# The first column of x laid out by TensorE, four-head attention in chunks of 4,4,4,4,4,3,3 with its scaling on other engines, and every engine loop written out

## The edit

The column of x is loaded with one row of it to a partition, on ScalarE's queue; PE multiplies each column of it, broadcast, with the identity, and ScalarE copies the result into x0row. Attention is written out in chunks of 4, 4, 4, 4, 4, 3 and 3 tiles; DVE scales head 0 of h in one instruction and ScalarE the other heads. All other loops (layer 0, the projections, layer 3) are written out without a change of their bodies; in_pairs, in_fours and skewed now call the body for every t.

```diff
+SIZE1 = [4, 4, 4, 4, 4, 3, 3]
+AT1 = [sum(SIZE1[:c]) for c in range(len(SIZE1))]
-def in_pairs(eng, n, body):
-    body(0, 0)
-    body(1, 1)
-    last = n - 2 + n % 2 if n % 2 == 0 else n - 1
-    with eng.Fori(2, last - 1, 2) as t:
-        body(t, 0)
-        body(t + 1, 1)
-    for t in range(last, n):
+def in_pairs(n, body):
+    for t in range(n):
         body(t, t % 2)
...
 # weights stage, SyncE
-                for t0 in range(0, NP, NP // 2):
-                    n = min(NP // 2, N - t0)
-                    sp.dma_start(scr["x0"][t0:t0 + n], w["x"][t0:t0 + n, 0:1].rearrange("a b -> (a b)")).then_inc(x0_stored, 16)
             first.load(sp)
-            sp.wait_ge(x0_stored, 2 * 16)
-            sp.dma_start(first.x0row[:, 0:N], scr["x0"][0:N].partition_broadcast(P)).then_inc(first.x0_in, 16)
...
+        @block.scalar
+        def _(act):
+            tail = (T - 1) * P
+            x0_in = w["x"][0:tail, 0:1].rearrange("(t p) a -> p (t a)", p=P)
+                act.dma_start(x0col[:, 0:T - 1], x0_in).then_inc(x0col_in, 16)
+                act.wait_ge(x0col_zero, 1)
+                for lo, hi in ((0, SPLIT), (SPLIT, TAIL)):
+                    act.dma_start(x0col[lo:hi, T - 1:T], w["x"][tail + lo:tail + hi, 0:1]).then_inc(x0col_in, 16)
+            for c in range(NCH):
+                w0 = chunk_tiles(c) * P
+                act.wait_ge(x0_done, c + 1)
+                nc.scalar.copy(first.x0row[:, c * CW:c * CW + w0], px0[c % 2][:, 0:w0]).then_inc(first.x0_in, 1)
...
+            def x0_rows():                       # TensorE, between the folds and the other transposes
+                pe.wait_ge(x0col_in, 3 * 16)
+                for c in range(NCH):
+                    if c >= 2:
+                        pe.wait_ge(first.x0_in, c - 1)
+                    for i in range(chunk_tiles(c)):
+                        t = c * CT + i
+                        last = nc.tensor.matmul(px0[c % 2][:, i * P:(i + 1) * P], x0col[:, t:t + 1].to_broadcast([P, P]),
+                                                ident[:], start=True, stop=True)
+                    last.then_inc(x0_done, 1)
...
 # four-head attention: the scaling of h
-        def scale(t, b):
-            nc.gpsimd.tensor_tensor(h[:, t, :, :], h[:, t, :, :],
-                                    self.Bj[:, t, :].unsqueeze(2).to_broadcast([P, H, d + 1]),
-                                    ALU.mult).then_inc(self.hB_ready, 1)
-        in_pairs(pool, T, scale)
+    def vector_scale(self, dve):
+        h = self.h
+        self.nc.vector.tensor_tensor(h[:, :, 0, :], h[:, :, 0, :], self.Bj[:, :, 0:1].to_broadcast([P, T, self.d + 1]),
+                                     ALU.mult).then_inc(self.hB0_ready, 1)
+    def scalar_scale(self, act):
+        h = self.h
+        act.wait_ge(self.exps_ready, 3)
+        for head in range(1, self.H):
+            for j in range(T):
+                last = self.nc.scalar.activation(h[:, j, head, :], h[:, j, head, :], ACT.Copy,
+                                                 scale=self.Bj[:, j, head:head + 1])
+            last.then_inc(self.hB_ready, 1)
...
 # four-head attention, VectorE (TensorE, SyncE, GpSimd and ScalarE in the same way)
+            A.vector_scale(dve)
+            for c in range(NCH):
+                w, i0 = SIZE1[c] * P, AT1[c] * P
                 for head in range(H):
                     dve.wait_ge(rho_in[head % 2], 32 * c + 16 * (head // 2) + 16)
-                    def step(j, b):
-                        b = (b + T * head) % W
+                    for j in range(T):
                         n = T * (H * c + head) + j
                         dve.wait_ge(w_free, n + 1)
                         nc.vector.scalar_tensor_tensor(
...
-                    in_fours(dve, T, step)
-            in_pairs(dve, NCH, chunk)
```

More of the change, by code:

```diff
@@ L55, in warm, with in_fours, skewed @@
 def warm(t):
-    return not isinstance(t, int) or t >= 2
-def in_pairs(eng, n, body):
-    body(0, 0)
-    body(1, 1)
-    last = n - 2 + n % 2 if n % 2 == 0 else n - 1
-    with eng.Fori(2, last - 1, 2) as t:
-        body(t, 0)
-        body(t + 1, 1)
-    for t in range(last, n):
-        body(t, t % 2)
[L72 to L80, removed]
-        body(s, s % 4)
[L84 to L92, removed]
+    return t >= 2
+def in_pairs(n, body):
+    for t in range(n):
+        body(t, t % 2)
+def in_fours(n, body):
+    for s in range(n):
+        body(s, s % 4)
+def skewed(body):
+    for j in range(-2, T + 1):
         body(j, j % 2)
 def exists(t):
-    return not isinstance(t, int) or 0 <= t < T
+    return 0 <= t < T
 class Layer0Inputs:
@@ L158, in weights_block @@
         ndiag = sb("ndiag", [P, K, P])
+        x0col = sb("x0col", [P, T])
         ps = [ctx.enter_context(nc.psum_tensor(f"w_ps{i}", [P, D], F32)) for i in range(2)]
+        px0 = [ctx.enter_context(nc.psum_tensor(f"w_px0_{i}", [P, CW], F32)) for i in range(2)]
         loaded, consts, matrix_done, bank_read, chain = (
             sem("loaded"), sem("consts"), sem("matrix_done"), sem("bank_read"), sem("chain"))
-        x0_stored, stored, bcol_in = sem("x0_stored"), first.folds_stored, sem("bcol_in")
+        x0col_zero, x0col_in, x0_done = sem("x0col_zero"), sem("x0col_in"), sem("x0_done")
+        stored, bcol_in = first.folds_stored, sem("bcol_in")
         wide_ready, diag_ready = sem("wide_ready"), sem("diag_ready")
@@ L200, in _ @@
             sp.dma_start(scr["bias"], bias[:]).then_inc(stored, 16)
+        @block.scalar
+        def _(act):
+            tail = (T - 1) * P
+            x0_in = w["x"][0:tail, 0:1].rearrange("(t p) a -> p (t a)", p=P)
+            with nc.allow_non_contiguous_dma("the first column of x, a row of it to a partition"):
+                act.dma_start(x0col[:, 0:T - 1], x0_in).then_inc(x0col_in, 16)
[6 more added lines that the diff above has]
+                nc.scalar.copy(first.x0row[:, c * CW:c * CW + w0], px0[c % 2][:, 0:w0]).then_inc(first.x0_in, 1)
         @block.gpsimd
@@ L344, in body @@
             def body(t, b):
-                edge = isinstance(t, int) and t == T - 1
-                if isinstance(t, int) and t == 0:
+                edge = t == T - 1
+                if t == 0:
                     return
                 for hf in range(2):
-                    if hf == 1 and not (isinstance(t, int) and t < 2):
+                    if hf == 1 and not (t < 2):
                         features(t - 1, 1 - b)
@@ L364, in features @@
                     sp.wait_ge(res_done, t - 1)
-                if isinstance(t, int) and t == T - 1:
+                if t == T - 1:
                     sp.wait_ge(last_pad, 3)
@@ L421, in columns @@
                 for c in (2 * hf, 2 * hf + 1):
-                    if c >= 2 or not (isinstance(t, int) and t == 0):
+                    if c >= 2 or not (t == 0):
                         pe.wait_ge(cols_ready, 4 * t + c - 1)
@@ L430, in transpose0 @@
             def transpose0(t, b):
-                pe.wait_ge(x_in[b], 8 * (t - b) + 16 + (16 if isinstance(t, int) and t == T - 1 else 0))
-                if not (isinstance(t, int) and t == 0):
+                pe.wait_ge(x_in[b], 8 * (t - b) + 16 + (16 if t == T - 1 else 0))
+                if not (t == 0):
                     pe.wait_ge(xT_ready, t)
@@ L481, in convert @@
             def convert(t, b, hf):
-                edge = 16 if isinstance(t, int) and t == T - 1 else 0
+                edge = 16 if t == T - 1 else 0
                 act.wait_ge(rows_in[hf], 16 * t + 16 + edge)
-                if not (isinstance(t, int) and t == 0):
+                if not (t == 0):
                     act.wait_ge(tp_done, 4 * (t - 1) + 2 * (hf + 1))
@@ L497, in columns @@
             def columns(t, hf):
-                if isinstance(t, int) and t == 0 and hf == 0:
+                if t == 0 and hf == 0:
                     act.wait_ge(first.folds_stored, 4 * 16)
@@ L570, in sums @@
                 dve.sem_inc(rows_free[hf], 1)
-                if isinstance(t, int) and t == T - 2:
+                if t == T - 2:
                     dve.wait_ge(conv_done, 2 * t + hf + 1)
@@ L586, in norm @@
             def norm(t, b):
-                first = isinstance(t, int) and t == 0
+                first = t == 0
                 link = Chain(dve, chain, 2, t)
@@ L754, in pool_denominators, with pool_tile @@
         pool.wait_ge(self.rden_ready, c + 1)
-    def pool_tile(self, pool, att, c, i):
+    def pool_tile(self, pool, att, n, i):
         nc, H, d, z, e, rl = self.nc, self.H, self.d, self.z, self.e, self.rl
-        n, b = CT * c + i, i % 2
+        b = n % 2
         x = self.xin[b]
-        if not (isinstance(n, int) and n == 0):
+        if not (n == 0):
             pool.wait_ge(self.tile_done, n)
@@ L780, in pool_tile, with scalar_tile @@
         nc.gpsimd.tensor_tensor(self.rstd[:], self.var[:], self.mhalf[:], ALU.pow).then_inc(self.rstd_ready, 1)
-    def scalar_tile(self, act, c, i):
+    def scalar_tile(self, act, n, i=0):
```

(103 more changed lines are left out.)

75 lines of the change are left out of this document (35 added, 40 removed).

## The computation

```python
# x [3327, 512] f32; adj [3327, 3327] int32, about 0.24% ones
def L0(x, adj, w_self, w_neigh):
    s = adj_f @ x[:, 0]                     # only the first column of x
    s = where(sum(adj, 1) > 0, s, 0)
    return relu(x @ w_self.T + s[:, None] * sum(w_neigh, 1)[None, :])
def L1(x, adj, W, a):                       # 4 heads of 128
    h = (x @ W) by heads
    e = leaky_relu(h @ a1 [:, None] + h @ a2 [None, :], 0.2), masked by adj
    return elu(softmax(e) @ h)
def L2(x, adj, W_lin, attn_w):              # the same with 8 heads of 64, no elu
    ...
def L3(x, adj, ...):
    agg = mask @ x / max(deg, 1)
    return relu(concat(x @ W_self + b_self, agg @ W_nb + b_nb) @ W_comb + b_comb)
x = layernorm(x + L0(x)); x = layernorm(x + L1(x)); x = layernorm(x + L2(x)); x = layernorm(x + L3(x))
```

## Baseline

| stretch of the span, us | PE busy | DVE busy | ACT busy | POOL busy | granted PE clock | DMA share |
|---|---|---|---|---|---|---|
| 0 to 40 (weights) | 31.23 | 9.49 | 0.00 | 2.06 | 1.00 | 0.62 |
| 40 to 80 | 18.04 | 11.10 | 0.00 | 0.00 | 0.79 | 0.13 |
| 80 to 120 | 3.97 | 6.97 | 8.48 | 1.38 | 0.50 | 0.83 |
| 120 to 440 (layer 0) | 263.98 | 269.12 | 207.15 | 81.70 | 0.94 | 0.52 |
| 440 to 480 (four heads) | 33.70 | 39.72 | 0.65 | 34.02 | 0.97 | 0.02 |
| 560 to 1200 (four heads, projection) | 613.41 | 590.67 | 138.99 | 219.00 | 1.00 | 0.12 |
| 1420 to 2100 (eight heads) | 680.00 | 647.20 | 79.52 | 24.53 | 1.00 | 0.12 |
| 2300 to 2662 (layer 3) | 346.67 | 87.18 | 114.16 | 14.36 | 0.99 | 0.19 |

### Its profile

How to read it: one execution, slowest core, us unless ns; L and a number is a source line. 1 busy time by engine, 2 the same in 40 slices (tenths; PEclk the granted TensorE clock), 3 DMA queues, 4 the chain that set the end, 5 groups by cost and what they waited for, 6 DMA issues and landing times. The chain is left out here.

```text
span 2662.5 us, 50930 instructions
## 1 busy us (share of the span) xinstructions
PE 2424.6 (91%) x19027; PEld 1509.6 (57%) x19027; DVE 1979.7 (74%) x2584; ACT 646.4 (24%) x1414; POOL 411.7 (15%) x420
## 2 busy tenths in 40 slices
PE   7198886999999999896999999999999589999998
PEld 3154444999999998642333333333333244478886
DVE  3289997889999999997999999999999811212132
ACT  0277761012222222306000000021111311133332
POOL 0022225123333343500000000000000211000000
PEclk9599998999999999998999999999999899999999
DMA  4665550100111010220010001111211164202122
GB/s 115 196 202 197 201 157 22 29 24 30 34 32 36 28 35 30 81 63 28 21 34 21 27 21 33 36 45 56 63 57 30 59 217 150 77 29 88 48 75 75
DMA packets 100650, 186.41 MB, mean 70 GB/s; under 512 B 39029, under 2 KB 40109, under 8 KB 99625
## 3 DMA queue, kind: packets, MB, share of 16 engines
q1 hardware_dynamic: 73561, 150.44, 17.6%
q10 hardware_dynamic: 22800, 20.45, 2.3%
q0 software_dynamic: 4160, 13.63, 1.4%
HBM read 136.63 MB, written 47.88 MB: 69 GB/s over the span
## 5 line engine op out<-in xcount | busy, mean ns | idle before, releaser
L1309 PE MATMUL a_acc<-a_wgt,hbuf 128*32 128x416 f32 x9984 | 873.4, 513 | 8.9 <-DVE a_wgt L1265 8.9
L1265 DVE SCALAR_TENSOR_TENSOR a_wgt<-a_rho_b,f_qj,adjT 128x1664 f32<-128x1664 f32 x416 | 800.1, 1944 | 39.3 <-DMA a_rho_b<-rho 4.4
L1048 PE MATMUL a_acc<-hbuf,a_wgt 128*128 (+1 forms) x5408 | 627.7, 277 | 36.6 <-DVE a_wgt L1018 36.2
L1018 DVE SCALAR_TENSOR_TENSOR a_wgt<-a_rho_b,a_qj,adjT 128x512 f32<-128x512 f32 (+1 forms) x728 | 607.5, 875 | 55.4 <-PE a_acc L1048 16.8
L1309 PEld LDWEIGHTS a_acc<-a_wgt,hbuf 128*32 128x32 f32 x9984 | 337.3, 110 | 544.7 <-issue 544.4
L1048 PEld LDWEIGHTS a_acc<-hbuf,a_wgt 128*128 128x128 f32 x5408 | 612.3, 192 | 52.2 <-issue 48.5
L1620 PE MATMUL l_acc<-l_parts,l_cols 128*128 (+1 forms) x1352 | 308.4, 390 | 5.1 <-ACT l_cols L1603 2.9
L1620 PEld LDWEIGHTS l_acc<-l_parts,l_cols 128*128 128x128 f32 x1352 | 253.3, 188 | 60.6 <-issue 5.2
L1653 DVE SCALAR_TENSOR_TENSOR l_zres<-l_acc,l_rdeg,l_zres 128x512 f32<-128x512 f32 x26 | 19.5, 751 | 219.6 <-PEq L1626 205.4
L1603 ACT CAST l_cols<-adjT 128x512 fp32r (+3 forms) x182 | 107.1, 590 | 202.6 <-PE l_acc L1620 201.5
L1321 POOL TENSOR_TENSOR a_rstd<-a_var,a_mhalf 128x1 f32<-128x1 f32 x13 | 24.5, 1887 | 831.5 <-ACT a_var L1363 831.5
(11 more groups left out here) (180 smaller groups left out, 1716.4 us busy)
## 6 DMA issues: line engine op xcount, KB each, us to landing
l_rows<-in_adj_dram SPq DMA_DIRECT2D x25, 832.0 KB
l_rows<-in_adj_dram SPq DMA_DIRECT2D x25, 831.5 KB
a_rho_b<-rho SPq DMA_DIRECT2D x16, 832.0 KB, 4.2
x<-l_x POOLq DMA_DIRECT2D x26, 256.0 KB, 2.7
a_xin<-x ACTq DMA_DIRECT2D x26, 256.0 KB, 2.7
x<-a_xin ACTq DMA_DIRECT2D x26, 256.0 KB, 2.0
p_xin<-x SPq DMA_DIRECT2D x26, 256.0 KB, 2.7
l_xin<-x SPq DMA_DIRECT2D x26, 256.0 KB, 2.7
```

The costliest lines, as they stand in the source:

```text
L1018: nc.vector.scalar_tensor_tensor(out=wgt[b][:, 0:w], in0=rho_b[head % 2][:, 0:w], scalar=A.qj[:, bass.ds(j, 1), head], in1=adjT[:, bass.ds ...
L1048: last = nc.tensor.matmul(bank[m][:, (i - i0) * (d + 1):(i - i0 + 1) * (d + 1)], wgt[b][:, i * P:(i + 1) * P], h[:, bass.ds(j, 1), head, : ...
L1265: nc.vector.scalar_tensor_tensor(out=wgt[:, n % W, :], in0=rho_b[u % 2][:], scalar=F.qj[:, j, head:head + 1], in1=adjT[:, j, half * FD:(ha ...
L1309: last = nc.tensor.matmul(acc[u % 2][k][32 * g:32 * g + 32, :].rearrange("p (t c) -> p t c", c=32), weights[k], streams[:, :, 32 * g:32 * ...
```

## Expected

The start was taken to wait for a transfer, four-head attention to be limited by PE, layer 0 to keep DVE well occupied. Terms 45 + 30 + 15 + 10 = 100 us gave 2572 us, range 2535 to 2615 us.

## On the chip

The edit saved 3.3% of the run time.

The kernel after takes 2580.19 us (median; 2578.84 to 2582.80), the kernel before 2669.78 us: a ratio of 0.9665, 95% interval 0.9646 to 0.9685, or 89.6 us less. The profiled execution's span is 2581.0 us against 2662.5 us, 81.5 us less: the profiled execution of before was quicker than its median (2664.24 us), and that of after was the longest of its four (2582.80 us).

What follows compares the result with a forecast made beforehand.

Steps and rivals of the forecast that it cites:

- 45 us for the start: Start: column of x spread over partitions on another queue; weights end near 66 us, stores follow at once; about 45 us less.
- 30 for the four-head attention: Four-head attention: scaling moved to DVE and ScalarE, loop ends removed, chunks of three tiles cut PE's waits for DVE; 30 us.
- 15 for layer 0: Layer 0: each turn of a two-tile loop seems to cost 1.65 us; twelve turns would be 20 us, counted as 15.
- 10 for layer 3 and the second projection: Layer 3 and second projection: loops turn the same way as layer 0's, but PE is nearly full; 10 us.
- The feared fetch of instructions: Layers 0, 3 and chunk steps: written-out code stalls on memory reads, losing over 100 us, near 2690 us; slower given 0.03.

## Review

### Why the prediction was right, and where it was not

**The outcome and its main cause.** The change was forecast to bring 100 us (2572 us) and brought 89.6 us (2669.78 to 2580.19). Half of it is the start: with the old start put back into the kernel after, it took 2624.54 us, 44.4 us more. The main cause there is one transfer of 1663 single words, behind which SyncE's queue stood for 62.25 us: with the old start kept and only that transfer cut into 1648 and 15 words, the kernel took 2571.41 us. With the scaling of h put back alone it took 2589.99 us, 9.8 us more; the loops alone, written out in the kernel before, brought 28.3 us. These three come to 82.5 us; of the remaining 7 us the traces give 1 to 2 us to the chunk sizes, and the rest was not assigned. It is little more than the spread of the kernel before from job to job (medians from 2668.24 to 2671.86 us), and the two profiled executions differ by 81.5 us.

Term by term the forecast was 45 us for the start, 30 for the four-head attention, 15 for layer 0 and 10 for layer 3 and the second projection. The first two came out; the last two were too large.

**The start: the term of 45 us was right, its cause was only half seen.** The forecast read that SyncE held the stores of the weights back behind the gather of x's column, and let another queue and the layout by PE cure it; why the gather was slow it did not ask. The timeline of SyncE in the kernel before shows the hold:

```profile
17.68 5.53 SPq L189 DMA_DIRECT2D x_row<-in_x_dram  x2
23.25 62.25 SPq L127 DMA_DIRECT2D l_rows<-in_adj_dram  x2
...
93.69 0.33 SPq L192 DMA_DIRECT2D l_x0row<-x_row  x1
```

Two issues of adj's first rows took 62.25 us, where they took 0.84 us with the spread column on the same queue in front of them, and the wait for the row ended only at 93.69 us. The transfers of the same kernel, first from 17 to 24 us, then from 24 to 84 us:

```profile
DMA packets 3808, 2.21 MB, mean 316 GB/s; under 512 B 2733, under 2 KB 2733, under 8 KB 3808
...
DMA packets 1621, 0.02 MB, mean 0 GB/s; under 512 B 1620, under 2 KB 1620, under 8 KB 1620
## 3 DMA queue, kind: packets, MB, share of 16 engines
q1 hardware_dynamic: 1620, 0.01, 11.8%
```

Only 1620 of the 3327 words were left after 24 us: the first 1664 went in a few microseconds, and the other 1663 then trickled at 27 packets a microsecond (1620 / 60) with next to nothing else in flight, and with 11.8% of the 16 engines' time taken, that is about two engines' worth. With the old gather kept on SyncE's queue, but cut into 1664, 1648 and 15 words, some 1650 words moved in 12 us, 138 a microsecond, and the kernel took 2571.41 us, 53.1 us less than with 1664 and 1663 and even 8.8 us less than the change as made. So the main cause of the start's gain is that the transfer of 1663 words, a prime number, no longer stands in the queue. Neither the other queue nor the layout by PE was needed: the spread column loaded from SyncE's queue took 2578.33 us, the same as the change, and the old gather moved to ScalarE's queue took 2647.65 us, worse than leaving it where it was (2624.54 us). The layout by PE takes 6.1 us, as estimated, and lies on the path: the last store is issued at 64.47 us with it and at 58.46 us without it. That accounts for 6 of the 8.8 us; the rest was not followed.

The Trainium skill, DMA: Bandwidth & Descriptors, section "Why a DMA increments its semaphore by 16 and not by 1", says that a transfer uses the largest number of engines up to 16 that divides the slowest dimension on both sides. By that rule 1664 (16 x 104) and 1648 (16 x 103) use 16 engines, 15 words 15, and 1663, which is prime, a single one. The two cuts go the way of the rule; the profile does not name the engines, and the packet time of 1.9 engines (0.118 x 16) differs from the rule's one, which packets that overlap on one engine could explain, but no run here shows it.

**The four-head attention: 30 us forecast, 27.9 us measured** (657.4 to 629.5 us from first to last matmul). The parts that the forecast had named, without sizes, were the right ones: the first head, slowed by GpSimd's scaling, the ends of the loops, and the narrow last chunk. DVE's steps in the first head took 1484 ns on average while GpSimd scaled h beside them, 751 ns without it, and 1501 ns again with the scaling put back in written-out code; the first head went from 37.5 to 25.1 us. DVE's new instruction is mostly hidden in its wait for rho (the row that is broadcast for each head), and ScalarE's 78 take 22.97 us, which end at 404.48 us, before the first head does at 413.1 us:

```profile
381.51 22.97 ACT L750 ACTIVATE hbuf<-hbuf,a_Bj 128x129 f32<-128x129 f32 x78
...
382.17 3.64 DVE L742 TENSOR_TENSOR hbuf<-hbuf,a_Bj 128x3354 f32<-128x3354 f32 x1
```

The loops' turns are most of the rest: with the loops alone written out the attention is 16.0 us shorter. The last two chunks, of 3 and 3 tiles in place of 4 and 2, bring 1 to 2 us. The Trainium skill, SBUF — State Buffer, section "Who interferes with whom", says that a DVE instruction with two SBUF inputs contends with a GpSimd instruction that reads SBUF; this case's 1484 against 751 ns agree.

**Layer 0: 15 us forecast, 9.2 us from the loops alone.** This step failed. It took the uneven spacing of SyncE's issues, 12.13 and 10.48 us in turn, for the cost of a loop's turn (1.65 us every two tiles, 20 us in all, counted as 15). But such a spacing needs no loop: late in layer 0 of the kernel after the issues come 11.39, 10.22 and 11.39 us apart. What the loops cost is in the mean over many tiles. The first and the last issue of 18 such steps, in the kernel before and then in the kernel after:

```profile
167.11 3.72 SPq L360 DMA_DIRECT2D l_rows<-in_adj_dram  x2
...
370.50 0.33 SPq L360 DMA_DIRECT2D l_rows<-in_adj_dram  x1
```

```profile
124.71 3.34 SPq L368 DMA_DIRECT2D l_rows<-in_adj_dram  x2
...
320.56 0.33 SPq L368 DMA_DIRECT2D l_rows<-in_adj_dram  x1
```

That is 11.30 us a tile before and 10.88 us after, 0.84 us for the two tiles of a turn and not 1.65. SyncE's issues mostly wait for DVE, the busiest engine there (237.97 of the 264 us from 148 to 412 us), and DVE's tiles were even in the kernel before, 11.22 and 11.40 us apart (first sums of three tiles, timeline):

```profile
300.37 1.02 DVE L565 SCALAR_TENSOR_TENSOR l_prod<-l_rows,l_x0row 128x832 f32<-128x832 int32 x1
...
311.59 1.02 DVE L565 SCALAR_TENSOR_TENSOR l_prod<-l_rows,l_x0row 128x832 f32<-128x832 int32 x1
...
322.99 1.02 DVE L565 SCALAR_TENSOR_TENSOR l_prod<-l_rows,l_x0row 128x832 f32<-128x832 int32 x1
```

Where the loops cost time there shows in DVE's idle time (last column: idle us before, releasers), over 24 tiles, of the kernel before and then of the kernel after:

```profile
L579 DVE SCALAR_TENSOR_TENSOR l_prod<-hbuf,l_avec 128x128 f32<-128x128 f32 x192 | 50.2, 331 | 9.6 <-DVE l_prod L565 7.8 <-ACT hbuf L524 1.7
...
L595 DVE SCALAR_TENSOR_TENSOR l_s_i<-degree,l_s 128x1 f32<-128x1 f32 x24 | 3.8, 159 | 4.9 <-DVE l_prod L579 3.4
```

```profile
L586 DVE SCALAR_TENSOR_TENSOR l_prod<-hbuf,l_avec 128x128 f32<-128x128 f32 x191 | 49.7, 330 | 5.2 <-ACT hbuf L531 1.9 <-DVE l_prod L572 0.5
...
L602 DVE SCALAR_TENSOR_TENSOR l_s_i<-degree,l_s 128x1 f32<-128x1 f32 x24 | 3.8, 159 | 0.8
```

These two groups waited 14.5 us before and 6.0 us after, 8.5 us less, which is near the 9.2 us by which layer 0 is shorter with the loops alone written out (301.8 to 292.6 us, from the first cast into adjT to the last projection). In the kernel after, layer 0 is only 3.3 us shorter (301.8 to 298.5 us): it starts 46 us earlier, and 5.6 us of that are given back, since with the old start put back it took 292.9 us. Of these, 3.7 us are lost before its first projection (28.1 us after the first cast, against 24.4 us with the old start); the rest was not followed.

**Layer 3 and the second projection: 10 us forecast, 4 to 5 us measured.** The second projection gained 5.7 us (105.2 to 99.5 us). Layer 3 gained nothing (513.1 us before, 513.9 us with the loops alone written out, 514.6 us after); the forecast had noted that PE is nearly full there and still counted something for it.

**The feared fetch of instructions** (code written out is read from memory and would stall the engines, with an end near 2690 us) did not show as a loss of any stage: the larger of the two instruction queues moved 2.46 MB instead of 1.64 MB, 0.4% of the engines' span instead of 0.3%, and eight-head attention, whose code did not change, took 874.1 us against 872.9 us.

### What to carry to other kernels

When one transfer holds a queue for tens of microseconds at next to 0 GB/s, look at its length before moving it or computing around it: here cutting 1663 words into 1648 and 15 was worth some 50 us, while the same gather on another queue cost 23 us more. Read what a loop costs from the mean over many turns and from the idle time of the engine that sets the pace, not from the rhythm of an engine that waits for it. And a scaling that runs "beside" the critical engine on GpSimd is not free where both read SBUF: count the critical engine's steps with and without it.

### What was not expected of the hardware

The same gather of 3327 words took about 76 us from its issue to the end of the wait for it behind the weights on SyncE's queue (17.68 to 93.69 us) and 129 us when it was issued first on ScalarE's queue. There it moved 10 packets a microsecond from 20 to 70 us, beside 10.97 MB of SyncE's transfers, and 25 from 80 to 120 us with nothing beside it, and the weights' first matrix took 11.6 us to land against 5.7 us. Cut into 1664, 1648 and 15 words on SyncE's queue the gather was over by 38.91 us, 21.6 us after its issue. A step of DVE with two inputs took 1484 ns beside GpSimd's scaling and 751 ns without it.
